# Four input tiles normalised on ScalarE, the first weights in another place of the load order

### Which function is being tuned?

```python
def _layernorm(x, axis=-1, eps=1e-05):
    m = jnp.mean(x, axis=axis, keepdims=True)
    v = jnp.var(x, axis=axis, keepdims=True)
    return (x - m) / jnp.sqrt(v + eps)

x = L0_attn_hidden_states                                   # (2, 1024, 256)
x = x + _L0_attn_ref(_layernorm(x), Wq, Wk, Wv, Wo)         # 16 heads, 4 key heads, rotary on half of each head
x = x + _L0_ffn_ref(_layernorm(x), w1, w2, w3)              # ternary weights
x = x + _L1_attn_ref(_layernorm(x), wq, wk, wv, wo)         # windowed attention
x = x + _L1_ffn_ref(_layernorm(x), w1, b1, w2, b2)          # ternary weights, gelu
```

### What was edited?

Tiles 4 to 7 are normalised by ScalarE as `x * rstd + shift`, where GpSimd computes `shift = -(mean * rstd)` in two operations for each tile. VectorE normalises tiles 0 to 3 only, and its statistics and normalisations stand in another order. The transfer of the first projection's weights moves from ScalarE's queue to SyncE's, between the second and third pair of input tiles. TensorE does 2 warm-up matmuls where it did 6 ahead of the first transposition.

```diff
--- before.py
+++ after.py
@@ -206,6 +206,7 @@
         on = sb("on", [P, KV0, SO])
         mneg = sb("mneg", [P, len(MT) + 2 * NH], F16)
         warm = sb("warm", [P, BANK], F16)
+        shift = sb("shift", [P, NK])
         vals = sb("vals", [P, NT, NR])
         less16 = sb("less16", [P, 2 * KC * F1 // U_PIECES], F16)
 
@@ -254,6 +255,8 @@
         stat_done = sem("stat_done")
         var_ready = sem("var_ready")
         eps_added = sem("eps_added")
+        mul_done = sem("mul_done")
+        shift_done = sem("shift_done")
         rstd_ready = sem("rstd_ready")
         xn_ready = sem("xn_ready")
         xn_moved = sem("xn_moved")
@@ -359,6 +362,16 @@
             e.wait_ge(eps_added, i + n)
             pool.tensor_tensor(r, r, mhalf[0:rows, 0:n], ALU.pow).then_inc(rstd_ready, n)
 
+        def ln_shift(t):
+            pool.tensor_tensor(shift[:, t:t + 1], mv[:, t, 0:1], rstd[:, t:t + 1], ALU.mult).then_inc(mul_done, 1)
+            pool.wait_ge(mul_done, t - 3)
+            pool.tensor_scalar(shift[:, t:t + 1], shift[:, t:t + 1], -1.0, None, ALU.mult).then_inc(shift_done, 1)
+
+        def ln_norm_act(e, t):
+            e.wait_ge(xn_ready, t)
+            e.wait_ge(shift_done, t - 3)
+            act.activation(xkn[:, t, :], xk[:, t, :], ACT.Identity, bias=shift[:, t:t + 1], scale=rstd[:, t:t + 1]).then_inc(xn_ready, 1)
+
         def ln_norm(e, use, t):
             i = ln_index(use, t)
             rows = P if use == 0 else ROWS[t]
@@ -571,6 +584,8 @@
             for i in range(4):
                 loads(xk_loaded[i], (xk[:, 2 * i:2 * i + 2, :],
                                      x_in[2 * i * P:2 * (i + 1) * P, :].rearrange("(t p) d -> p t d", p=P)))
+                if i == 1:
+                    loads(wqkv0_loaded, (wqkv0_s[:], wqkv0.rearrange("(k p) f -> p k f", p=P)))
             for i in range(4):
                 e.wait_ge(xk_loaded[i], 16)
             e.wait_ge(wqkv0_loaded, 16)
@@ -1019,7 +1034,7 @@
 
 
 
-            keep_warm(6, 7)
+            keep_warm(2, 7)
             turn_keys(0)
             keep_warm(2, 7)
             turn_keys(1)
@@ -1240,7 +1255,6 @@
         @block.scalar
         def _(e):
             e.dma_start(id32[:], ident).then_inc(ident_loaded, 16)
-            e.dma_start(wqkv0_s[:], wqkv0.rearrange("(k p) f -> p k f", p=P)).then_inc(wqkv0_loaded, 16)
             for dst, src in ((c0[:].rearrange("p t c -> p (t c)"), cos0), (s0[:].rearrange("p t c -> p (t c)"), sin0)):
                 e.dma_start(dst, src).then_inc(tables0_loaded, 16)
 
@@ -1406,6 +1420,8 @@
             move_qkv(0)
             move_qkv(1)
             qk_high(0)
+            ln_norm_act(e, 4)
+            ln_norm_act(e, 5)
             move_keys(2)
             move_keys(3)
             qk_high(1)
@@ -1416,6 +1432,8 @@
             qk_high(2)
             move_qb(0)
             move_qkv(4)
+            ln_norm_act(e, 6)
+            ln_norm_act(e, 7)
             qk_high(3)
             move_qb(1)
             move_keys(6)
@@ -1786,21 +1804,19 @@
                 key_stats(n)
             for n in range(2):
                 ln_norm(e, 0, n)
-            for n in range(2, 6):
-                key_stats(n)
+                key_stats(n + 2)
+            ln_norm(e, 0, 2)
+            key_stats(4)
+            ln_norm(e, 0, 3)
+            key_stats(5)
             rope0(0)
-            for n in range(2, 5):
-                ln_norm(e, 0, n)
             rope0(1)
-            ln_norm(e, 0, 5)
             key_stats(6)
             key_stats(7)
             rope0(2)
             move_qa(0)
             move_k(0)
             rope0(3)
-            ln_norm(e, 0, 6)
-            ln_norm(e, 0, 7)
             rope0(4)
             move_qa(1)
             move_k(1)
@@ -2016,9 +2032,14 @@
                 pool.tensor_tensor(x[:, t, :], x[:, t, :], b2r[:], ALU.add).then_inc(b2_done, 1)
 
 
+            for n in range(4, 6):
+                ln_shift(n)
             qk_low(0)
             qk_low(1)
             ln_pow(e, 0, 6, 2)
+            for n in range(6, 8):
+                e.wait_ge(rstd_ready, 8)
+                ln_shift(n)
             for n in range(2, 8):
                 qk_low(n)
 
```

### What does the profiler show before the change?

How to read it: one execution, slowest core, us unless ns; L and a number is a source line. 1 busy time by engine, 2 the same in 40 slices (tenths; PEclk the granted TensorE clock), 3 DMA queues, 4 the chain that set the end, 5 groups by cost and what they waited for, 6 DMA issues and landing times.

```text
span 184.2 us, 4537 instructions; the slowest of 8 cores (184.2 to 185.4 us)
## 1 busy us (share of the span) xinstructions
PE 173.6 (94%) x1697; PEld 105.6 (57%) x1697; DVE 145.4 (79%) x302; ACT 108.2 (59%) x261; POOL 113.2 (61%) x129
## 2 busy tenths in 40 slices
PE   7989898999999999999999999999999999999793
PEld 2547642554545434445555555765546878798582
DVE  6699889869796975779788898639999969971663
ACT  2157677788988779867584823342315565455340
POOL 6498310299999999951543629987479855471100
PEclk9999999999999999999999999999999999999999
DMA  5669999999200000000000000221000130000001
GB/s 154 188 211 319 243 369 309 314 322 220 26 0 4 2 0 4 0 4 0 0 4 0 5 0 0 50 47 22 18 0 4 32 56 17 0 0 4 0 0 57
DMA packets 13684, 13.83 MB, mean 75 GB/s; under 512 B 5632, under 2 KB 12000, under 8 KB 13408
## 3 DMA queue, kind: packets, MB, share of 16 engines
q1 hardware_dynamic: 12960, 13.03, 24.9%
q10 hardware_dynamic: 704, 0.52, 1.1%
HBM read 12.24 MB, written 0.26 MB: 68 GB/s over the span
## 4 chain that ended last, share of the span: by engine, by line
PE 42%; POOL 26%; DVE 20%; issue 6%; DMA 4%; ACT 1%; POOLq 0%; SPq 0%; DVEq 0%
PE psum L832 9%; POOL work L1992 7%; POOL t L1990 7%; POOL t L1994 5%; PE psum L948 5%; DMA area<-x_in 4%; PE psum L799 3%; PE psum L767 3%; PE psum L917 3%; PE psum L935 3%; PE psum L754 2%; PE psum L886 2%; DVE mneg L1648 2%; POOL area L1999 2%; DVE stats L349 2%
## 5 line engine op out<-in xcount | busy, mean ns | idle before, releaser
L1325 ACT ACTIVATE area<-psum 128x320 f32<-128x320 f32 (+1 forms) x96 | 42.2, 496 | 9.9 <-PE psum L754 8.5
L1648 DVE TENSOR_REDUCE mneg<-psum 128x1 f16<-128x1024 f32 x31 | 37.1, 1221 | 9.5 <-PE psum L708 9.4
L754 PE MATMUL psum<-area 128*128 128x320 f16 (+1 forms) x96 | 27.7, 330 | 0.7 <-ACT area L1325 0.4
L767 PE MATMUL psum<-area 128*32 128x160 f32 (+1 forms) x512 | 22.3, 292 | 0.1
L708 PE MATMUL psum<-area 128*128 128x512 f16 x62 | 18.5, 381 | 0.2 <-DVE mneg L1572 0.2
L1990 POOL TENSOR_SCALAR t<-area,thr 128x1408 f16<-128x1408 f32 (+2 forms) x4 | 12.1, 3032 | 9.7 <-DVE thr L1583 9.6
L754 PEld LDWEIGHTS psum<-area 128*128 128x128 f16 x96 | 9.0, 97 | 15.6 <-ACT area L1325 8.2
L767 PEld LDWEIGHTS psum<-area 128*32 128x32 f32 x512 | 12.7, 109 | 9.2 <-issue 5.9
L2007 POOL TENSOR_TENSOR area<-area 128x512 f32<-128x512 f32 (+1 forms) x11 | 13.9, 1268 | 5.4 <-DVE area L1705 4.2
L948 PE MATMUL psum<-wo_s,area 128*128 128x256 f32 x64 | 15.2, 382 | 0.0
L948 PEld LDWEIGHTS psum<-wo_s,area 128*128 128x128 f32 x64 | 11.7, 190 | 1.8 <-issue 0.2
(11 more groups left out here) (159 smaller groups left out, 417.1 us busy)
## 6 DMA issues: line engine op xcount, KB each, us to landing
wq_s<-wq SPq DMA_DIRECT2D x1, 2048.0 KB, 12.1
area<-f1w SPq DMA_DIRECT2D x2, 1024.0 KB, 17.1
wo_s<-wo SPq DMA_DIRECT2D x1, 2048.0 KB, 21.1
area<-w SPq DMA_DIRECT2D x2, 704.0 KB, 4.9
area<-x_in SPq DMA_DIRECT2D x4, 256.0 KB, 6.8
area<-vals SPq DMA_DIRECT2D x32, 32.0 KB, 1.9
area<-w SPq DMA_DIRECT2D x1, 640.0 KB, 7.3
wk_s<-wk SPq DMA_DIRECT2D x1, 512.0 KB, 9.8
```

The source lines that it names most:

```text
L754: MM(bank(score_bank(step, part))[:, 0:heads * group_size(step)], KT[:, j, kt * P:(kt + 1) * P], q, start=True, stop=True).then_inc(st_rea ...
L767: last = MM(psum[QD * h:QD * h + QD, 7, 0:n], V0[:, kt, GJ[r][1], :], prob0[:, step % PR, h * n:(h + 1) * n], start=(kt == 0), stop=(kt == ...
L1325: act.activation(prob0[:, step % PR, part * n:(part + 1) * n], bank(score_bank(step, part))[:, 0:n], ACT.Exp, scale=float(D0) ** -0.5).the ...
L1648: dve.tensor_reduce(mneg[:, which:which + 1], psum[:, b:b + 2, :], AX.XY, ALU.max, negate=True).then_inc(max_done, 1)
```

### What were the times without the change?

| what | value |
|---|---|
| time, median of 3 runs | 187.29 us (187.24 to 187.41) |
| the profiled execution: its time | 187.68 us |
| the profiled execution: span of its slowest core | 185.4 us (all cores 184.2 to 185.4) |
| granted TensorE clock, all cores | 1.00 |
| PE busy in the page's span of 184.2 us | 173.6 us (94%) |
| DVE busy | 145.4 us (79%) |
| POOL busy | 113.2 us (61%) |
| ACT busy | 108.2 us (59%) |

### What was expected?

The prediction took the chain from the program's start through VectorE to GpSimd's ternary weights and serial work as the bound; 0.6 + 0.3 = 0.9 us, less 0.1 for new waits, gave 0.8 us: 186.5 us, range 185.6 to 187.5.

### Did it help?

The kernel now needs 0.92% more time.

The changed kernel takes 189.29 us (median of 4 runs, 188.76 to 189.49) where the kernel before took 187.30: a ratio of 1.0092, 95% interval 1.0074 to 1.0109. It is slower by 0.9%. All times and ratios here and in the experiments leave out executions in a slower state that the chip falls into with either kernel (one of the four with six matmuls added, at 209.27 us, and two of the nineteen of the kernel before, at 208.19 and 209.40).

A forecast was written before the change was run, and what follows sets the result against it.

The forecast's parts named there:

- The front gains 0.6 us: Program start: four of twenty warm-up matmuls removed, up to 1.4 us by the mean, counted as 0.6; second input pair lands earlier.
- VectorE loses four normalisations: Tiles 4 to 7 leave VectorE, 1.8 us; ScalarE becomes the limit from about 12 to 20 us, so 0.3 counted.
- 0.1 us for new waits: Amount taken off the summed gain of 0.9 us for small new waits, leaving 0.8 us.
- A pass costs 0.37 us: Each of ScalarE's four normalisation passes over 128x256 costs 0.37 us, by its copy of that size; 1.5 us together.
- The strongest way to a slower end: Second normalisation, behind third tile's statistics, waits for a late second pair; first projection slips some 0.6 us; time about 188.0 us.
- What is gained before 22 us reaches the end nearly whole: Chain from program start to GpSimd's serial work: gains before 22 us reach the end nearly whole, unless a new wait takes them.

### Why was the prediction wrong?

I forecast 186.5 us, faster; it is 189.29. The main cause: two activations on ScalarE, 1.24 us together, stand ahead of the two copies that TensorE's third projection waits for. That keeps TensorE idle for 2.2 us on every core, and on some cores the granted clock then goes to half: 0.50 for some 3 us on three cores of the profiled run, and a mean clock about 1% lower on three to six cores of each run. With those two activations moved behind the two copies, and nothing else, the kernel took 187.38 us, 1.9 less.

- *The front gains 0.6 us (fewer warm-up matmuls, the second pair earlier).* Right in kind, a little too large: with only the weights' transfer and the warm-up changed the kernel took 186.97 us against 187.34, so 0.4. The first projection can't start before its weights are there, and TensorE waited up to 0.9 us for them on some cores.
- *VectorE loses four normalisations, 1.8 us, of which 0.3 reach the end, because ScalarE gets 1.5 us of passes in front of copies that feed TensorE.* This is the step that failed. I saw that the passes stand ahead of copies, and priced that as a smaller gain, with 0.1 us for new waits. The new wait was 2.2 us, and the third projection began 0.9 us later than before on a core that kept its clock (14.30 against 13.43 us): a loss in place of the 0.3. Even cores with a full clock ended 0.5 us later. What was missing was to lay ScalarE's list out in time: the copies ended at 13.69 us before, with ScalarE free from there to 14.43; behind the copies most of the two passes would have fallen into that room. When they were put there, the third projection began at 12.3 to 13.1 us over the eight cores, no later than the 12.5 to 13.5 of the kernel before.
- *A pass costs 0.37 us, by the copy of the same shape.* Mis-sized: 0.60 each. The copy has neither scale nor bias; this pass reads one of each per partition. The Trainium skill ("ScalarE: Activation LUTs", section "What ACT_TABLE_LOAD costs") gives 186 ns and 0.833 ns for each element of a row, and about 93 ns for each per-partition operand. For 256 elements and two operands that makes an estimate of 585 ns by that page; the trace agrees with 604. No run here took one operand away, so the reason is that page's and not a run's.
- *The clock.* It wasn't in the sum at all, which is the second thing that failed: its price was put at nothing. With six matmuls on the zero tile put into the wait, all cores kept full clock and the work on the slowest core ended 1.7 us earlier; the time was 188.46 us, and on two cores of the profiled run the final store came in about 0.9 us later, which stays unexplained. So the clock's share is shown at the end of the work (1.7 us), and in the time only for 0.8. On core 3 the stretch from the third projection to the second transposition of queries took 6.3 us at the lower clock (14.54 to 20.81), and 4.7 on core 2 (14.30 to 18.98), which kept its clock.
- *The strongest way to a slower end: the second pair lands near 8.4 us and holds up the second normalisation, 188.0 us.* Not what happened: with the weights out of its way the pair came in time (the statistics of tile 2 began at 6.52 us on the slowest core and at 7.44 on a core with full clock). But the mechanism is real: with the weights back in their old queue and all else of the normalisations as changed, VectorE waited 1.3 to 2.1 us there, and the kernel took 190.38 us. The two halves of the change hang together: the new order of the statistics needs the new order of the loads.
- *What is gained before 22 us reaches the end nearly whole.* Right, and so was the loss: GpSimd's ternary weights started 2.05 us later on the slowest core, and its span is 2.0 us longer.

### What carries over to other kernels?

When work moves to an engine that has room on average, write down that engine's list around the new calls and ask which other engine waits for the very next one: here two calls' difference in place was worth 1.9 of 189 us. An idle stretch of TensorE is to be priced twice, once for itself and once for the clock after it, and with eight cores the second price is paid as soon as one core pays it. When parts of a change are judged, time each alone: here one half gains 0.4 us and the other loses 3.0, which the loss of 2.0 of both together hides (and the two don't add up, since the second needs the first's order of loads).

### What did the runs show of the hardware?

- One wait of 2.2 us in otherwise busy TensorE work was followed by half clock on 3 of 8 cores in the profiled run, starting 0.4 to 1.4 us after the wait's end, for 3 to 3.5 us; the other five cores had the same wait and kept 1.00. Waits of 0.7 to 1.05 us in the other kernels were not followed by it in that stretch, and neither were waits of 1.3 to 1.6 us ahead of the second transposition, near 9 us, on three cores of the kernel with the normalisations on ScalarE and the loads as before. The Trainium skill ("TensorE: Matmul & The Clock Gate", section "Part 1: The HAM clock gate") says that where the clock changes isn't tied to the kernel's start and so differs from run to run; the fall 0.4, 1.1 and 1.4 us after the same wait on three cores agrees, and the counts of 3, 6, 3 and 4 cores in four runs fit it. Why the other cores kept their clock no run shows.
- An activation over 128x256 with scale and bias per partition took 0.60 us, the plain copy from PSUM of that shape 0.37.
- GpSimd's two operations for a shift, on one column (128x1), took 0.19 to 0.25 us each; all four for tiles 4 and 5 were done within 1.0 us, on core 2 from 12.01 to 12.99, and ScalarE's four activations had 0.1 us of idle time before them in all.
